# A four-layer graph network on one core: first layer's attention in one pass with a running maximum per node, edge scores made in the rank stage, degrees summed beside the first dense product

## What was changed

The score of an edge's features is made on VectorE in the rank stage, just before the edge is scattered, and travels in the table's row, which grows from 66 to 68 floats and also holds a constant one. The head means move into the rank stage. The score pass, the node maximum stage and the sum pass are replaced by one pass over the same 208 groups: it takes the maximum of each pair of columns, keeps a running maximum per node along the pairs of a block, weights by the exponent against that running maximum, and rescales the block's earlier sum by a factor when it adds a pair. The degrees are summed on VectorE from the count table that the first dense product reads. Beside the new pass GpSimd scatters 360 of the 782 id columns (520 beside the two passes before), beside the counts stage 342 (182 before).

```diff
--- before.py
+++ after.py
-RW = DE + 2
+RW = DE + 4
 BIG = 2.0 ** 100
+LEAST = -2.0 ** 90
...
+                sp.dma_start(k.att[:], a["L0_gnn_attn_W"].partition_broadcast(P)).then_inc(k.heads_in, 16)
+                sp.dma_start(k.att_b[:], a["L0_gnn_attn_b"].partition_broadcast(P)).then_inc(k.heads_in, 16)
...
+                    pool.wait_ge(scored, n + 1)
...
-                            act.copy(rows[:, s, :, :, DE:RW], od.meta[:].rearrange("p (q i) w -> p q i w", q=4)[:, :, ds(n * 2, 2), :]
+                            act.copy(rows[:, s, :, :, DE + 1:DE + 3], od.meta[:].rearrange("p (q i) w -> p q i w", q=4)[:, :, ds(n * 2, 2), :]
...
+                dve.memset(rows[:, :, :, :, DE:DE + 1], 1.0)
...
+                        for n, s, r in group(i, p, lag=3, loops=UL):
+                            dve.wait_ge(features_in[s], 16 * (loads_until(n) if isinstance(n, int) else 4 * (r + 1)))
+                            reuse(dve, scored, n, 2)
+                            dve.tensor_tensor(weighed_rows[:, s % 2], rows[:, s, :, :, 0:DE].rearrange("p q g f -> p (q g) f"),
+                                              over_blocks(k.att_m[:, D:D + DE], [P, 8, DE]), ALU.mult).then_inc(weighed, 1)
+                            dve.wait_ge(weighed, n + 1)
+                            dve.tensor_reduce(rows[:, s, :, :, DE + 3].rearrange("p q g -> p (q g)"), weighed_rows[:, s % 2], AX, ALU.add
+                                              ).then_inc(scored, 1)
...
-def dense_sum_stage(k, name, x, table, out, scale=None):
+def dense_sum_stage(k, name, x, table, out, scale=None, degrees=None):
...
+                if degrees is not None:
+                    for b in range(NB):
+                        dve.wait_ge(rows_in[b % 3], 16 * (b // 3 + 1))
+                        dve.tensor_reduce(degrees[:, b:b + 1], rows[:, b % 3, :], AX, ALU.add).then_inc(totalled, 1)
...
-def heads_stage(k):
...
-def score_stage(k, o, ids):
...
-def node_maximum_stage(k, o):
...
-def attention_sum_stage(k, o, acc, ids):
...
+def attention_stage(k, o, acc, even, ids):
...
             @block.scalar
             def _(act):
                 def body(i):
+                    for p in range(R2):
+                        for n, s, r in turn(i, p):
+                            act.wait_ge(rows_in[s], 16 * (r + 1))
+                            reuse(act, exponents, n, R2, each=G // 2)
+                            for g in range(G):
+                                ins = act.activation(square[:, s, g, :], k.iota_row[:], ACT.Square, bias=rows[:, s, g, LO:LO + 1], scale=-1.0)
+                            ins.then_inc(masks, 1)
+                        for n, s, _ in turn(i, p, lag=3):
+                            act.wait_ge(differences, (n + 1) * (G // 2))
+                            reuse(act, added, n, R2, each=G // 2)
+                            act.activation(factor[:, s], difference[:, s], ACT.Exp).then_inc(factors, 1)
+                        for n, s, _ in turn(i, p, lag=5):
+                            act.wait_ge(exponents, (n + 1) * (G // 2))
                             reuse(act, summed, n, Q)
                             for g in range(G):
+                                ins = act.activation(weight[:, s % Q, g, :], exponent[:, s % Q, g, :], ACT.Exp, bias=rows[:, s, g, SCORE:SCORE + 1])
+                            ins.then_inc(weights, 1)
+                        for n, s, _ in turn(i, p):
+                            act.copy(o.slot[:, ds(n * G, G), :], rows[:, s, :, LO:SRC + 1]).then_inc(slots_kept, 1)
+                rounds(act, body, LOOPS2)
+                act.wait_ge(ended, 1)
+                act.activation(even[:], own[:, 2, :], ACT.Exp)
+
+            @block.tensor
+            def _(pe):
+                def body(i):
+                    for p in range(R2):
+                        for n, s, _ in turn(i, p, lag=1):
+                            pe.wait_ge(masks, n + 1)
+                            reuse(pe, maxima, n, 4)
+                            for g in range(G):
+                                tile = score_bc[:, s % 4, g * P:(g + 1) * P]
+                                pe.matmul(tile, square[:, s, g, :], k.far_off[:], start=True, stop=False)
+                                mm = pe.matmul(tile, rows[:, s, g, SCORE:SCORE + 1].to_broadcast([P, P]), k.ident[:], start=False, stop=True)
+                            mm.then_inc(spread, 1)
+                        for n, s, _ in turn(i, p, lag=3):
+                            pe.wait_ge(shifts, (n + 1) * (G // 2))
+                            reuse(pe, exponents, n, 2, each=G // 2)
+                            for q in range(G // 2):
+                                mm = pe.matmul(shift_bc[:, s % 2, q * P:(q + 1) * P],
+                                               shift[:, s, q:q + 1].to_broadcast([P, P]), k.ident[:], start=True, stop=True)
+                            mm.then_inc(shift_rows, 1)
+                        for n, s, _ in turn(i, p, lag=6):
+                            pe.wait_ge(weights, n + 1)
+                            pe.wait_ge(slots_kept, n + 1)
+                            reuse(pe, added, n, 2, each=G // 2)
+                            sum_pairs(pe, lambda g: weight[:, s % Q, g, :], lambda g: rows[:, s, g, 0:ONE + 1],
+                                      lambda q: sums[:, s % 2, q * P:q * P + ONE + 1]).then_inc(summed, 1)
+                rounds(pe, body, LOOPS2)
 
             @block.vector
             def _(dve):
...
+                def before(s, q):
+                    return shift[:, s, 0:1] if q else shift[:, (s - 1) % R2, 1:2]
+
+                def move(n, s, q):
+                    pair = n * (G // 2) + q
+                    if not isinstance(pair, int) or pair:
+                        dve.wait_ge(shifts, pair)
+                    if q == 0:
+                        dve.wait_ge(maxima, n + 1)
+                        reuse(dve, shift_rows, n, R2)
+                    dve.scalar_tensor_tensor(shift[:, s, q:q + 1], before(s, q), fresh[:, ds(pair, 1)],
+                                             pair_max[:, s % Q, q:q + 1], ALU.add, ALU.max).then_inc(shifts, 1)
+
+                def fall(n, s, q):
+                    pair = n * (G // 2) + q
+                    dve.wait_ge(shifts, pair + 1)
+                    if q == 0:
+                        reuse(dve, factors, n, R2)
+                    dve.scalar_tensor_tensor(difference[:, s, q:q + 1], before(s, q), fresh[:, ds(pair, 1)],
+                                             shift[:, s, q:q + 1], ALU.add, ALU.subtract).then_inc(differences, 1)
+
+                def lower(n, s, q):
+                    if q == 0:
+                        dve.wait_ge(shift_rows, n + 1)
+                        reuse(dve, weights, n, Q)
+                    dve.scalar_tensor_tensor(exponent[:, s % Q, 2 * q:2 * q + 2, :], square[:, s, 2 * q:2 * q + 2, :], -BIG,
+                                             over_blocks(shift_bc[:, s % 2, q * P:(q + 1) * P], [P, 2, P]), ALU.mult, ALU.subtract
+                                             ).then_inc(exponents, 1)
+
+                def gather_sum(blocks, n, s, p, q):
+                    b = blocks(p, q)
+                    if q == 0:
+                        dve.wait_ge(summed, n + 1)
+                    if q or not isinstance(n, int) or n:
+                        dve.wait_ge(added, n * (G // 2) + q)
+                    block_sum = acc[:, ds(b, 1), :].rearrange("p b w -> p (b w)")
+                    dve.scalar_tensor_tensor(block_sum, block_sum, factor[:, s, q:q + 1], sums[:, s % 2, q * P:q * P + ONE + 1],
+                                             ALU.mult, ALU.add).then_inc(added, 1)
+
...
                 def body(i):
+                    with blocks_of(k, dve, o, i, lag=7, ring=R2) as blocks:
+                        for p in range(R2):
+                            for n, s, _ in turn(i, p, lag=2):
                                 dve.wait_ge(spread, n + 1)
+                                reuse(dve, shifts, n, Q, each=G // 2)
+                                dve.tensor_reduce(pair_max[:, s % Q], score_bc[:, s % 4].rearrange("p (q e) -> p q e", q=G // 2), AX, ALU.max
+                                                  ).then_inc(maxima, 1)
+                            for n, s, _ in turn(i, p, lag=4):
+                                lower(n, s, 0)
+                            for n, s, _ in turn(i, p, lag=2):
+                                move(n, s, 0)
+                            for n, s, _ in turn(i, p, lag=4):
+                                lower(n, s, 1)
+                            for n, s, _ in turn(i, p, lag=2):
+                                move(n, s, 1)
+                            for n, s, _ in turn(i, p, lag=7):
+                                dve.wait_ge(factors, n + 1)
+                                gather_sum(blocks, n, s, p, 0)
+                                keep(blocks, n, s, p, 0)
```

(148 more changed lines are left out.)

97 lines of the change are left out of this document (11 added, 86 removed).

## The program it belongs to

```
# first layer: attention over each node's incoming edges
attn_scores = concatenate([x[dst], edge_features]) @ attn_W + attn_b   # 4 heads
scores_mean = attn_scores.mean(axis=1)
max_scores  = segment_max(scores_mean, dst)
exp_scores  = exp(scores_mean - max_scores[dst])
sum_exp     = segment_sum(exp_scores, dst)
weights     = exp_scores / (sum_exp[dst] + 1e-6)
messages    = segment_sum((edge_features @ ev_W + ev_b) * weights[:, None], dst)
x = layernorm(x + x + relu(messages @ out1_W + out1_b) @ out2_W + out2_b)
# second layer: attention over src; third: a message network over dst
# fourth layer, three times: h_neigh = segment_sum(h[src], dst) / max(deg, 1)
```

## The kernel as it stood

| | before |
|---|---|
| median of 3 runs | 6408.83 us (6402.89 to 6410.85) |
| profiled execution | 6398.52 us, span 6396.7 us |
| mean granted TensorE clock | 0.815 |
| TensorE busy | 4302.0 us (67%) |
| TensorE weight loads | 3530.0 us (55%) |
| VectorE busy | 3729.8 us (58%) |
| ScalarE busy | 1397.5 us (22%) |
| GpSimd busy | 3275.7 us (51%) |

### Its profile

One profiled execution on the slowest core, in us unless ns is written; L12 is line 12 of the kernel. 1 busy time (PEld: TensorE's weight loads), 2 busy tenths in 40 slices (PEclk: granted clock), 3 DMA queues, 4 the chain that ended last, 5 costly groups with the idle time before them and its releaser, 6 DMA issues. The chain is left out here.

```text
span 6396.7 us, 112522 instructions
## 1 busy us (share of the span) xinstructions
PE 4302.0 (67%) x28672; PEld 3530.0 (55%) x28673; DVE 3729.8 (58%) x11172; ACT 1397.5 (22%) x4370; POOL 3275.7 (51%) x3236
## 2 busy tenths in 40 slices
PE   5333332585888765666567777776499999967776
PEld 4222221564788534444346666666398988953333
DVE  6333332799777768886427777776644444551223
ACT  2000000121444214565001111111133333320000
POOL 2777776885772366000007777775077777740000
PEclk9999999898555565555788888887699999998888
DMA  6111111321221103454332222223033333346554
GB/s 210 53 52 52 53 53 46 85 73 47 51 51 51 26 20 95 130 153 123 132 140 78 76 77 77 76 77 52 22 77 76 77 76 77 78 40 246 195 186 153
DMA packets 627850, 561.70 MB, mean 88 GB/s; under 512 B 318802, under 2 KB 561230, under 8 KB 614942
## 3 DMA queue, kind: packets, MB, share of 16 engines
q1 hardware_dynamic: 511134, 396.74, 20.7%
q0 software_dynamic: 116608, 163.72, 10.6%
HBM read 416.34 MB, written 143.78 MB: 88 GB/s over the span
## 5 line engine op out<-in xcount | busy, mean ns | idle before, releaser
L1303 POOL DMA_INDIRECT es_rows<-table_kv,es_far x832 | 813.1, 977 | 1078.0 <-ACT es_far L1297 859.9
L274 POOL DMA_INDIRECT ids_by_src<-src_meta,at x782 | 898.0, 1148 | 333.2 <-issue 243.3
L1303 POOL DMA_INDIRECT ms_rows<-table_a,ms_far x832 | 812.9, 977 | 457.3 <-ACT ms_far L1297 240.6
L274 POOL DMA_INDIRECT rows_by_dst<-rk_rows,at x782 | 749.1, 958 | 348.3 <-issue 237.8
L859 PE MATMUL ct_slots<-ct_src_hot,ct_dst_hot 128*128 128x128 bf16 x1408 | 366.7, 285 | 278.5 <-issue 154.4
L583 DVE TENSOR_TENSOR rk_m<-rk_eq,before 128x1024 bf16<-128x1024 f32 x100 | 122.4, 1224 | 618.2 <-PE rk_eq L450 618.2
L1146 PE MATMUL as_sums<-as_wrows,as_oh 128*128 128x66 f32 x1664 | 401.6, 423 | 72.9 <-DVE sum L1140 72.3
L450 PE MATMUL rk_eq<-rk_oht 32*128 32x128 f32 x1600 | 123.8, 456 | 479.7 <-ACT rk_oht L488 479.7
L1146 PE MATMUL es_sums<-es_rows,es_woh 128*128 128x193 f32 x1664 | 428.9, 416 | 0.0
L1146 PEld LDWEIGHTS as_sums<-as_wrows,as_oh 128*128 128x128 f32 x1664 | 376.9, 332 | 86.6 <-DVE sum L1140 85.1
L1625 DVE TENSOR_SCALAR ms_oht<-ms_nodes,iota_col 128x512 bf16<-128x512 f32 x208 | 156.1, 751 | 379.4 <-PE ms_nodes L1153 375.8
(11 more groups left out here) (467 smaller groups left out, 10469.6 us busy)
## 6 DMA issues: line engine op xcount, KB each, us to landing
sg_gs_rows<-count_src SPq DMA_DIRECT2D x75, 1600.0 KB, 6.2
count_src<-ct_out SPq DMA_DIRECT2D x625, 64.0 KB
gs_rows<-count_dst SPq DMA_DIRECT2D x25, 1600.0 KB, 6.3
count_dst<-ct_out SPq DMA_DIRECT2D x312, 128.0 KB
rows_by_dst<-blank_row SPq DMA_DIRECT2D x1, 27456.0 KB
sc_rows<-rows_by_dst SPq DMA_DIRECT2D x208, 132.0 KB, 2.1
as_rows<-rows_by_dst SPq DMA_DIRECT2D x208, 132.0 KB
ms_feat<-rows_by_dst SPq DMA_DIRECT2D x208, 128.0 KB
```

The lines of the kernel that those rows point to most:

```text
L274: pool.indirect_dma_start(table, bass.IndirectOffsetOnAxis(ap=at[0:lanes, place:place + 1], axis=0), rows[0:lanes], None).then_inc(sent, 16)
L1303: pool.indirect_dma_start(rows[:, s, g, 0:table.shape[1]], None, table, bass.IndirectOffsetOnAxis(ap=far[:, s, g:g + 1], axis=0)).then_inc ...
```

## Timing with the edit

Run time went down by 6.6%.

The changed kernel takes 5981.65 us (median of 4 runs, 5980.41 to 5989.58) against 6406.93 us before: a ratio of 0.9339, 95% interval 0.9323 to 0.9355, so 425 us or 6.6% less. The forecast was 6180 us.

A forecast was written before the change was run, and what follows sets the result against it. VectorE was taken to bound the new pass: 208 x 3.5 = 728 us, plus 50 and 15, 793 us replacing 1057. With 35 us elsewhere that is -229 us, from 6409 to 6180 us, range 6060 to 6320.

The forecast's parts named there:

- the mechanism: Attention: one pass over 208 groups replaces the score and sum passes, together 4.55 us a group, at 3.5 us a group.
- VectorE's cost per group: New pass: one maximum, two exponent passes and eight small operations take 3.2 us a group, 3.5 us with waits between engines.
- The stretch that is replaced: From the head means at 1110.9 us to the far-ends copies at 2168.4 us: 1057.5 us.
- The next engine, TensorE: New pass: score spread, shift spread and sums take about 2.7 us a group in all, near saturation.
- the score spread: New pass, on TensorE: 1.5 us a group at full clock.
- the other twelve passes: New pass, on TensorE: the shift spread and the sums, within about 2.7 us a group that includes the score spread's 1.5.
- ScalarE: New pass: eight 128x128 activations, with two small ones, take about 3.0 us a group.
- The clock: New pass: TensorE near saturation, so the full clock was expected to hold, as in the score pass.
- The start and the ends: New pass: some 50 us while first rows wait behind the weight loads, and 15 us at the ends.
- The rank stage: About 1.4 us more VectorE work in each of 100 units, and row numbers waiting for late features: 30 us allowed.
- The rest: Counts stage takes more id scatters, degrees hide behind the first dense product's transfers: 5 us.
- The strongest way to a slower kernel: New pass with TensorE at half clock: about 5.3 us a group, pass 1170 us, kernel 6555 us; slower given 0.09.

## Review

### Why the prediction was wrong: the mechanism held, VectorE's cost per group was put too high

**The main cause of the outcome.** Two passes over the edge table and a stage between them became one pass, and the one pass costs what its fullest engine costs. Before, each of 208 groups of edges cost 1.86 us in the score pass and 2.67 us in the sum pass, and between them lay 56 us of the node maximum stage, without a matmul (the stretch in us, its length, then busy us and instructions of PE, PEld, DVE, ACT and POOL, then granted clock, DMA share, GB/s):

```profile
1550.00:1605.00 55.00, 0.00 (x0) 0.00 (x0) 45.56 (x86) 0.00 (x0) 2.18 (x3) 0.51 0.00 0
```

In the single pass a group costs 2.70 us, so the attention takes 619.5 us instead of 1057.5. Of these 438 us the rank stage gives back 11 and the other stages 9, which leaves 418 us in the profiled executions and 425 us in the medians. With only the scores moved to the rank stage and both passes kept, the kernel before gained 97 us; the other 326 us came with the single pass. They include TensorE's clock, which was 0.50 in the sum pass and is 1.00 in the single pass: with the clock of the old sum pass held at 1.00 by extra matmuls the kernel before gained 60 us.

**What sets the pace of the new pass.** TensorE, at its full 2.4 GHz. A group has 24 TensorE passes of 0.109 us. With four more of them in each group the pass went from 2.70 to 3.06 us a group and the kernel took 76 us more. With two VectorE copies taken out of each group it went to 2.61 us, and the kernel's time fell by 10 us, with overlapping intervals. ScalarE is close behind: without those copies it was busy 99% of the time.

**The stretch that is replaced** was read rightly: 1057.5 us from the head means to the far-ends copies.

**The step that failed** is VectorE's cost per group: one maximum, two exponent passes and eight small operations were forecast at 3.2 us, with waits 3.5 us, and taken as the pace. The engine was busy 2.43 us a group. Its operations do last 3.23 us when their mean durations are added, which is what the forecast added; but consecutive VectorE instructions overlap, by 0.07 us each on average, and eleven of them in a group make that 0.8 us. The profile before showed it. The score pass had four VectorE operations in a group, of 0.413, 0.682, 0.409 and 0.678 us, 2.18 us in all, at a pace of 1.86 us (busy us, mean ns):

```profile
L1068 DVE TENSOR_TENSOR sc_other<-iota_row,sc_rows 128x512 bf16<-128x512 f32 x208 | 141.9, 682 | 0.0
L1075 DVE TENSOR_REDUCE pair_max<-sc_score 128x512 f32 x200 | 135.6, 678 | 0.0
L1066 DVE TENSOR_TENSOR sc_prod<-sc_rows,att_m 128x256 f32<-128x256 f32 x208 | 85.9, 413 | 46.8 <-DMA sc_rows<-rows_by_dst 46.8
L1072 DVE TENSOR_REDUCE sc_sg<-sc_prod 128x4 f32<-128x256 f32 x208 | 85.2, 409 | 0.0
```

The next engine, TensorE, was forecast at 2.7 us and took 2.68, in part by luck: the score spread was put at 1.5 us, TensorE's busy time in the old score pass, and takes 1.33 us when TensorE is full, while the other twelve passes were put at 1.2 us and take 1.3. The pace was 2.70 us instead of 3.5, so 208 x 0.8 us = 166 us of the 198 us missed lie in this one term. The range, 6060 to 6320 us, left no room for it.

**ScalarE** was forecast at 3.0 us a group and was busy 2.56, for a like reason. The Trainium skill, "ScalarE: Activation LUTs", section "What ACT_TABLE_LOAD costs", puts an activation with a pointer as bias at about 280 ns plus 0.833 ns an element, with some 93 ns of overlap between neighbours. The trace agrees: 387 to 389 ns each over 128 elements, and four in a row take 1.27 us, which is some 94 ns of overlap between neighbours.

**The clock** was forecast to stay full because TensorE would be nearly saturated. It did stay full, 1.00 through the steady part, after 0.72 in the first 67 us; that saturation is the reason is not shown. For it speaks the old sum pass. It ran at 0.50 with TensorE busy 85%; a dense stretch ahead of it raised the clock for some microseconds only, and extra matmuls in every group brought it to 1.00 and saved 60 us. Against a simple rule speaks the rank stage. There two profiled executions with the same TensorE work stood at different clocks, the first with both passes kept and only the scores moved, the second that of the changed kernel; and ahead of the old score pass the clock was 1.00 while TensorE did nothing (the third row, from the kernel before; columns as above, the clock third from the end):

```profile
300.00:600.00 300.00, 108.06 (x870) 82.32 (x870) 134.22 (x252) 16.71 (x58) 227.74 (x238) 1.00 0.20 54
300.00:600.00 300.00, 108.13 (x870) 82.37 (x870) 133.59 (x247) 17.08 (x59) 228.03 (x237) 0.51 0.20 54
1080.00:1113.00 33.00, 0.00 (x0) 0.00 (x0) 1.52 (x4) 0.00 (x0) 14.79 (x16) 1.00 0.05 16
```

The rank stage's time did not follow its clock: with the scores made in it, its last scatter started at 1104.6, 1105.3, 1106.1 and 1109.7 us in four executions with a mean clock of 0.77, 0.53, 0.52 and 0.61. The Trainium skill, "TensorE: Matmul & The Clock Gate", Part 1, section "What's actually happening", has it that the half rate is the default state and activity releases it. The rise in the new pass and under the extra matmuls agrees with that; the 33 us at 1.00 without a matmul do not, and the measurement decides.

**The start and the ends** were forecast at 65 us and took 58. **The rank stage** was allowed 30 us and took 11.3, and 6 to 8 us in three more executions: GpSimd's scatters are its pace, they became 8.4 us longer in all, and the later feature loads did not hold them up (no wait of theirs but the first exceeded 0.3 us). These 19 us are over half of what VectorE's term does not explain. **The rest** was allowed 5 us and took 8.7, which is no more than executions of the same stages differ by (4228 to 4239 us in four of the kernels with two passes); the degree sums hid beside the dense product. The strongest way to a slower kernel that the forecast named, TensorE at half clock in the new pass, did not come about in any of the three profiled executions of that pass.

### What to carry to other kernels

For an engine that runs many short instructions, take its pace from busy time over a stretch divided by the groups in it, and not from the sum of mean durations: here the sum was a third too high and chose the wrong engine as the limit. When two passes are fused, add the loads engine by engine and take the largest; here three engines stand at 90% busy or more in the new pass. Read the granted clock of each stage too: here extra matmuls in every group of the old sum pass paid for themselves through the clock, and a warm start ahead of it did not. But the rank stage shows that the same TensorE work can run at either clock.

### What the runs showed of the hardware

Filler matmuls made the old sum pass faster: 1664 more bf16 matmuls of 256 columns, and the kernel took 60 us less, as the clock went from 0.50 to 1.00 and a group from 2.67 to 2.38 us. With 48 dense matmuls ahead of the pass and no fillers, the mean clock was 0.76 in the first 12 us, and 0.53 and 0.50 in the next 10 and 74 us.

TensorE's passes, each with 128 columns of stationary data of its own, came every 0.11 us at full clock, over 65 moving columns nearly as over 128: 24 in 2.61 us, 28 in 3.06 us, and 12 in 1.33 us in the score pass. In the new pass without its two VectorE copies, eight weight loads for 65 columns were issued in 0.84 us and twelve for 128 columns in 1.33 us, 0.105 and 0.111 us each.

GpSimd's id scatters took 1.54 us each beside the old score pass, where VectorE was busy all the time, and 0.96 us beside the new pass, where VectorE was busy 90% with other operations. With the scores' product and its sum taken out of the old score pass they took 1.02 us, though VectorE was still busy 94% with the mask and the maximum. So the product, its sum, or VectorE's never being idle held them up; the runs do not show which.
